# Other group sizes (3, six times 4, 3, 2 images), and gathered rows in the tile of image rows

## The chip, the cores and the metric

One core of a Trainium2 chip runs the whole program. The time is the device time of one execution in microseconds; the kernel before took 1842.83 us (median of 3 runs, 1842.61 to 1844.56). TensorE (PE) multiplies matrices, VectorE (DVE) and ScalarE (ACT) work on rows of 128 partitions, GpSimd (POOL) does elementwise work and issues indirect transfers, SyncE (SP) issues transfers.

## What is computed

32 images of 3 x 224 x 224 become 196 patch embeddings of width 256 each (patches of 16 x 16, a matrix, a bias, position rows). 128 text rows are appended, so each image has S = 324 rows. Then

```
h = concat([patches(x) @ W_embed + b_embed + pos_embed, txt])
h = h + attention(layernorm(h))      # 8 heads, decay mask, group norm, gate, W2
h = h + experts(layernorm(h))
```

Attention has no softmax: scores times a decay that falls with distance, applied to the values, normalised per head, added to a gate (`gated * sigmoid(gated)`), and projected. The expert layer has 8 experts with a hidden width of 1024. In each image each expert chooses CAP = 81 of the 324 rows, those with the greatest probability (softmax over experts); its output for a row is that probability times w2(gelu(w1 x)), added to the row.

## The kernel before

**Stages of an image.** Attention of image i is a list of steps `("attn", i, p)`, p from 0 to 12: embedding (0), transposing the normalised rows (1), q (2), gate and routing logits (3), state (4), scores (5, 6), applying them to the values (7, the retention, L770), rows per head (8), transposing back (9), output projection (10), and second norm, whose rows go to a DRAM scratch as two 16-bit halves (11, 12). `first_norm`, `post` and `second_norm` on VectorE stand between them. `keep_clock` (L816) puts matmuls with no use between the steps of the first images, up to the first window.

**Groups.** `SIZES` (L49) splits the images into 9 groups; before: 2, seven times 4, 2. `FIRST` gives each group's first image, `GROUP` the group and place of an image. The experts work on one group at a time. Expert number e (0 to 71) means expert e % 8 of group e // 8; it gathers 81 rows of each image of the group, so its matmuls stream SIZES x 81 columns: 162 or 324. Each has 48 matmuls for w1 (`first`, L898, L914) and 48 for w2 (`second`, L919, L936): three products of 16-bit halves. ScalarE makes the Gelu (L1062), ScalarE or VectorE the high half of the result (L1070, L1441), VectorE the low half (`split`, L1432, L1445). The gathered rows `xg` are turned by TensorE (L894) and copied by VectorE (L1430). The results are turned back (`turn_back`, L947), weighed (L1090), and scattered onto the output (L1601), in chunks of up to 128 rows: 2 for 162 rows, 3 for 324.

**Routing of a group.** When its last image is normalised: softmax (`soft`, `exp`, `prob`), transposing the probabilities (L866), then 11 rounds on VectorE that find the 8 greatest each (`choose`, L1391 to L1394), then `topk`, `index` (transpose at L880, copy at L1415) and `fetch` (L1586), which issues one gather per image and expert on GpSimd.

**Order.** `plan` (L325) writes one list of steps that all engines follow in order. The attention steps are the front; their gaps (`GAP`) say how much expert work may come between. A window begins at a step for which `opens` (L296) is true: at the second image of each group from the second group on, after step 7 for group 1 and after step 12 for the others, and at ("rest",), which is behind the routing of the last group. In a window the expert steps of the group before (`parts`) are spread evenly over the gaps of the front, and what is left is put at the window's end. So with the sizes before, the windows open at images 3, 7, 11, 15, 19, 23, 27, 31 and at the end.

```
def opens(step):

    if step[0] != "attn" or GROUP[step[1]][0] == 0 or GROUP[step[1]][1] != 1:
        return step[0] == "rest"
    return step[2] == (12 if calm(GROUP[step[1]][0] - 1) else 7)
```

**Weights.** Expert weights arrive as 32-bit numbers and are split into 16-bit halves once, beside the attention of images 0 to 3 (experts 0 and 1, and the maxima of expert 2) and beside the experts of group 0 (2 to 7), by `prepare_steps` (L252): maximum (L1454, VectorE), an all-reduce over partitions (L1623, GpSimd), scales (L1465 to L1475), high half (L1122, ScalarE), low half (L1481, VectorE). The halves go to a scratch in DRAM, from which all later groups load them (L979). Four buffers `raw` take the 32-bit halves: three in `raw3`, the fourth in a hole of `h1`, the tile of hidden results, which group 0 leaves free with its two images.

**Tiles.** `xt` and `xe` hold the image rows of one image, `xe` only on partitions 96 to 127; `xg` has its own tile, on partitions 0 to 80.

Of the kernel before, what the change touches and what calls it, by code (L numbers as in the profile page):

```python
# [21 lines left out]
F32 = mybir.dt.float32  # L22
F16 = mybir.dt.float16
# [7 lines left out]
P = 128  # L31
# [7 lines left out]
D = 256  # L39
# [6 lines left out]
FO = FF // P  # L46
CAP = 2 * S // NE
PAD = CAP + 1
SIZES = (2, 4, 4, 4, 4, 4, 4, 4, 2)  # L49
NG = len(SIZES)  # L50
G = max(SIZES)
FIRST = tuple(sum(SIZES[:g]) for g in range(NG + 1))
GROUP = tuple((g, s) for g in range(NG) for s in range(SIZES[g]))
NX = NG * NE
SL = G * CAP
# [16 lines left out]
WH = DH * FF  # L72
# [15 lines left out]
C_ROW = C_ID + P  # L88
ROW_SIZES = tuple(sorted(set(SIZES)))
C_ALL = C_ROW + len(ROW_SIZES)  # L90
# [13 lines left out]
def chunks(g):  # L104

    n = SIZES[g] * CAP
    return tuple((k0, min(P, n - k0)) for k0 in range(0, n, P))
# [245 lines left out]
def build(nc, x, txt, We, be, pos, Wq, Wk, Wv, W1, W2, gnw, gnb, gate, w1, w2, const, out):  # L353
    ctx = ExitStack()
    with ctx:
        def sb(name, shape, dt=F32):
            return ctx.enter_context(nc.sbuf_tensor(name, shape, dt))
# [38 lines left out]

        xt = sb("xt", [P, SIDE, WPIX])
        xe = sb("xe", [P, SIDE, WPIX])
        h = sb("h", [P, 2, 3, D])
        h2 = sb("h2", [P, 2, 3, D])  # L400
        st = sb("st", [P, 3, 6])
# [51 lines left out]
        gs = sb("gs", [P, 2, NE, NC])  # L453
        y = sb("y", [P, 2, NC, D])

        xg = sb("xg", [P, 2, G, 2 * D], F16)
        xin = sb("xin", [P, 2, DH, 2, SL], F16)
        wr = sb("wr", [P, 2, 2, 2, WH], F16)
        yT = sb("yT", [P, DH, SL])
        h1f = sb("h1f", [P, NH, 2, SL])  # L460
        h1 = sb("h1", [P, 2, 2, FO, SL], F16)
        raw3 = sb("raw3", [P, 3, WH])

        holes = h1[:, :, :, :, :].rearrange("p e k f n -> p e (k f n)").bitcast(F32)
        raw = [raw3[:, k, :].rearrange("p (a b) -> p a b", a=2) for k in range(3)]
        raw.append(holes[:, :, FO * SL // 2:FO * SL // 2 + WH // 2])

        def half_of(n, k):  # L470

# [1204 lines left out]
```

How the kernel before makes its waits and increments, by code:

```python
            @block.sync  # L558
# [26 lines left out]
                def place(g):  # L585
                    rows, per = NE * SIZES[g], SIZES[g] * CAP
                    sp.wait_ge(c_pick, g + 1)
                    if g:
                        sp.wait_ge(d_tail, 16 * pieces(NE * g) // NE)
                    sp.dma_start(scr_slot[0:rows * CAP].rearrange("(r k) t -> r (k t)", r=rows),
                                 pack[0:rows, :, :].rearrange("r k t -> r (k t)")).then_inc(d_c2, 16)
                    sp.wait_ge(d_c2, 16 * (g + 1))
                    if g == 0:
                        sp.wait_ge(c_slot0, 1)
                    if g >= 2:
                        sp.wait_ge(c_slout, g - 1)
                        sp.wait_ge(c_gs, gains(NE * (g - 1) - 1))
                    by_slot = scr_slot[0:rows * CAP].rearrange("(e k) t -> e k t", e=NE)
                    with nc.allow_non_contiguous_dma(reason="two words per slot"):
                        for c, (k0, n) in enumerate(chunks(g)):
                            sp.dma_start(slot[0:n, g % 2, :, c, :], by_slot[:, k0:k0 + n, :].rearrange("e k t -> k e t"))\
                                .then_inc(d_tail, 16)
# [9 lines left out]
                    if step[0] == "attn" and step[2] == 0 and step[1] + 1 < B:  # L613
                        i = step[1]
                        sp.wait_ge(M_EMB, i + 1)
                        load_image(i + 1)
# [66 lines left out]
                def fold_weights():  # L683
                    pe.wait_ge(d_cst, 16)
                    pe.wait_ge(d_weights, n_weights)
```

## Time and profile before

| | |
|---|---|
| median of 3 runs | 1842.83 us |
| the profiled execution | 1840.96 us, span 1839.2 us |
| PE, matmul busy | 1636.7 us (89%), 15178 instructions |
| DVE busy | 1306.5 us (71%) |
| ACT busy | 828.5 us (45%) |
| POOL busy | 775.2 us (42%) |
| mean granted clock of TensorE | 0.972 |
| DMA | 304.65 MB, mean 166 GB/s |

Busy shares are means over the whole span. The end of a matmul is modelled, and matmuls overlap, so PE's busy time is the time in which at least one was in flight. The granted clock is that of TensorE as a share of 2.4 GHz, over a stretch. Times in timelines are microseconds from the span's start; what stands in brackets is the idle time before the first of the instructions and what ended it.

### The profile page before, as it was taken

Reading aid. Unit: us, or ns where it says so; the run is one execution under the profiler, and the core shown is the slowest. Engines: PE = TensorE matmul, PEld = TensorE weight load, DVE = VectorE, ACT = ScalarE, POOL = GpSimd, SP = SyncE. Lnnn points to the kernel's source line nnn. Section 1 sums busy time; section 2 is a strip of 40 time slices with the busy share of each in tenths; the row PEclk is TensorE's granted clock in tenths of the full one; section 3 lists DMA queues with packets and bytes.
Section 4 is the critical chain, followed back from the end, with each engine's and each line's share of the span. In section 5 each row is a group of like instructions: output and inputs, shape, how many; then the busy total and the mean of one; then the engine's idle time right before and its main releaser. Section 6 shows DMA issues by size and latency. Waiting matters only on the chain. (4 is left out here: it accounts for less than half of the span.)

```text
span 1839.2 us, 38673 instructions
## 1 busy us (share of the span) xinstructions
PE 1636.7 (89%) x15178; PEld 1268.3 (69%) x15178; DVE 1306.5 (71%) x3459; ACT 828.5 (45%) x1566; POOL 775.2 (42%) x598
## 2 busy tenths in 40 slices
PE   3886777669999999999999999999999999899997
PEld 2553666557777677777777777777777777666676
DVE  4788788796678667876687667866787558755432
ACT  1230444344554445543455445444554444455454
POOL 0101322125443655335443654365534543376464
PEclk9998889799999999999999999999999999999999
DMA  9887598759877988787877877798878884466685
GB/s 135 166 181 133 80 217 188 147 149 179 175 172 158 191 178 167 162 172 150 180 150 146 184 178 171 161 190 180 167 160 172 163 158 139 114 181 182 163 244 146
DMA packets 215471, 304.65 MB, mean 166 GB/s; under 512 B 60643, under 2 KB 189883, under 8 KB 196859
## 3 DMA queue, kind: packets, MB, share of 16 engines
q1 hardware_dynamic: 139186, 123.86, 39.7%
q10 hardware_dynamic: 20552, 135.65, 21.9%
q0 software_dynamic: 55552, 42.68, 14.7%
q8 instruction: 120, 1.97, 0.5%
q14 instruction: 61, 0.49, 0.1%
HBM read 242.52 MB, written 59.41 MB: 164 GB/s over the span
## 5 line engine op out<-in xcount | busy, mean ns | idle before, releaser
L914 PE MATMUL pf<-xin,wr 128*128 128x324 f16 (+1 forms) x3456 | 481.1, 288 | 41.6 <-ACT h1f L1062 34.3
L1601 POOL DMA_INDIRECT out_dram<-y,slout x200 | 356.1, 1781 | 361.2 <-ACT y L1090 247.2
L936 PE MATMUL pf<-h,wr 128*128 128x324 f16 (+1 forms) x3456 | 453.4, 287 | 0.0
L914 PEld LDWEIGHTS pf<-xin,wr 128*128 128x128 f16 x3456 | 309.8, 98 | 170.9 <-ACT h1f L1062 44.7
L936 PEld LDWEIGHTS pf<-h,wr 128*128 128x128 f16 x3456 | 314.7, 98 | 107.7 <-issue 0.5
L1586 POOL DMA_INDIRECT xg<-x_split,idx x256 | 276.9, 1081 | 213.8 <-DVE idx L1415 125.0
L1062 ACT ACTIVATE h1f<-pf,wsc 128x324 f32<-128x324 f32 (+1 forms) x576 | 279.5, 497 | 177.4 <-PE pf L914 166.1
L1445 DVE SCALAR_TENSOR_TENSOR h<-h1f,wsc,h 128x648 f16<-128x648 f32 (+1 forms) x288 | 251.4, 883 | 82.1 <-ACT h L1070 77.9
L1079 ACT COPY yT<-pf 128x324 f32<-128x324 f32 (+1 forms) x144 | 57.2, 399 | 322.5 <-PE pf L936 322.5
L671 PE MATMUL pa<-we,xt 128*98 128x256 f32 x768 | 175.0, 385 | 0.0
L671 PEld LDWEIGHTS pa<-we,xt 128*98 128x98 f32 x768 | 165.9, 245 | 1.6
L1070 ACT ACTIVATE h<-h1f,wsc 128x648 f16<-128x648 f32 (+1 forms) x200 | 156.2, 781 | 6.5
L1556 POOL TENSOR_SCALAR s<-s,undo,gn 128x324 f32<-128x324 f32 x64 | 44.0, 773 | 188.0 <-DVE s L1264 181.1
L795 PE MATMUL pa<-w2g,oT 128*128 128x264 f32 (+2 forms) x512 | 98.6, 348 | 24.4 <-DVE oT L1307 24.3
L1090 ACT ACTIVATE y<-pf,gs 128x256 f32<-128x256 f32 (+1 forms) x200 | 79.5, 464 | 85.7 <-PE pf L947 84.5
L1237 DVE TENSOR_TENSOR sc<-pa,cst 98x784 f32<-98x784 f32 (+1 forms) x96 | 98.1, 1050 | 26.5 <-PE pa L755 26.4
L1441 DVE TENSOR_SCALAR h<-h1f,wsc 128x648 f16<-128x648 f32 (+1 forms) x88 | 53.8, 612 | 77.3 <-ACT h1f L1062 76.5
L1292 DVE TENSOR_REDUCE ss<-sq 128x16 f32<-128x512 f32 x64 | 32.3, 545 | 105.7 <-ACT sq L1039 105.1
L1570 POOL TENSOR_TENSOR kt<-xh,cst 98x512 f32<-98x512 f32 x32 | 43.1, 1347 | 149.9 <-DVE xh L1163 135.1
L795 PEld LDWEIGHTS pa<-w2g,oT 128*128 128x128 f32 x512 | 78.8, 199 | 36.4 <-DVE oT L1307 29.3
L1021 ACT ACTIVATE xT<-pa 128x648 f16<-128x648 f32 x32 | 22.8, 711 | 169.4 <-PE pa L679 169.4
L1561 POOL TENSOR_TENSOR xhl<-xs,xhl 128x768 f16<-128x768 f32 x32 | 67.6, 2113 | 57.1 <-ACT xhl L1055 47.1
(166 smaller groups left out, 2198.8 us busy)
## 6 DMA issues: line engine op xcount, KB each, us to landing
wr<-w_split ACTq DMA_DIRECT2D x128, 1024.0 KB, 6.7
xt<-in_x_dram SPq DMA_DIRECT2D x160, 196.0 KB
xt<-in_x_dram SPq DMA_DIRECT2D x96, 189.0 KB
w_split<-wr SPq DMA_DIRECT2D x16, 1024.0 KB, 5.9
raw<-in_L_ffn_w_dram SPq DMA_DIRECT2D x24, 512.0 KB, 9.5
xe<-in_x_dram SPq DMA_DIRECT2D x32, 196.0 KB
out_dram<-h SPq DMA_DIRECT2D x32, 196.0 KB
x_split<-xhl SPq DMA_DIRECT2D x32, 196.0 KB
```

The source lines that it names most:

```text
L671: last = pe.matmul(pa[0:HP, 0, D * c:D * (c + 1)], patches(xt, j, c), we[:, j, :], start=j == 0, stop=j == ES - 1)
L795: last = pe.matmul(pa[:, bank, o:o + d1 - d0], oT[:, hf, t0:t0 + P], w2g[:, hf, d0:d1], start=hf == 0, stop=hf == DH - 1)
L914: last = pe.matmul(pf[:, m % 2, 0:n], wr[:, e % 2, 0, wp, o:o + P], xin[:, e % 2, hf, xp, 0:n], start=k == 0, stop=k == 5)
L936: last = pe.matmul(pf[:, 2 + dh, 0:n], wr[:, e % 2, 1, wp, o:o + P], hidden(e)[:, hp, f, :], start=k == 0, stop=k == 3 * FO - 1)
L1062: act.activation(h1f[:, m // 2 % NH, m % 2, 0:n], pf[:, m % 2, 0:n], ACT.Gelu, scale=wsc[:, e % NE, 0:1])\
L1070: act.activation(hidden(e)[:, 0, f - 1:f + 1, :], h1f[:, m // 2 % NH, :, 0:n], ACT.Copy, scale=wsc[:, e % NE, 1:2]).then_inc(c_hh, 1)
L1090: act.activation(y[0:n, e % 2, c, :], pf[0:n, bank, o:o + D], ACT.Copy, scale=gs[0:n, group_of(e) % 2, e % NE, c:c + 1]).then_inc(c_y, 1)
L1237: return dve.tensor_tensor(dst, src, m, ALU.mult)
L1445: dve.scalar_tensor_tensor(hidden(e)[:, 1, f - 1:f + 1, :], pair, scale, hi, ALU.mult, ALU.subtract)\
L1561: pool.tensor_tensor(xhl[:, i % 2, :, 1, :], xs[:, :, :], xhl[:, i % 2, :, 0, :], ALU.subtract)\
L1586: pool.indirect_dma_start(out=xg[0:CAP, e % 2, s, :], out_offset=None, in_=scr_x[g % 3][0:SIZES[g] * S], in_offset=bass.IndirectOffsetOnAx ...
L1601: pool.indirect_dma_start(out=out_rows, out_offset=bass.IndirectOffsetOnAxis(ap=slout[0:n, g % 2, e % NE, c:c + 1], axis=0), in_=y[0:n, e ...
```

## The change

The sizes become 3, 4, 4, 4, 4, 4, 4, 3, 2. `FIRST` becomes 0, 3, 7, 11, 15, 19, 23, 27, 30, 32, and the windows open at images 4, 8, 12, 16, 20, 24, 28, 31 and at the end. Group 0 has three images now, so `h1` has no hole: the four weight buffers stand in one tile `raw4` of 2048 x 4 numbers of 4 bytes per partition. The 8192 bytes that it needs more come from `xg`, which becomes a view of `xe` on partitions that `xe` doesn't use. Expert matmuls of groups 0 and 7 stream 243 columns; in the tile of hidden results their rows are 243 elements of 2 bytes apart.

```diff
-SIZES = (2, 4, 4, 4, 4, 4, 4, 4, 2)
+SIZES = (3, 4, 4, 4, 4, 4, 4, 3, 2)
...
         xt = sb("xt", [P, SIDE, WPIX])
         xe = sb("xe", [P, SIDE, WPIX])
+        xg = xe[:, :, :].rearrange("p a w -> p (a w)").bitcast(F16)[:, 0:2 * G * 2 * D]\
+            .rearrange("p (e s d) -> p e s d", e=2, s=G)
...
-        xg = sb("xg", [P, 2, G, 2 * D], F16)
...
-        raw3 = sb("raw3", [P, 3, WH])
-        holes = h1[:, :, :, :, :].rearrange("p e k f n -> p e (k f n)").bitcast(F32)
-        raw = [raw3[:, k, :].rearrange("p (a b) -> p a b", a=2) for k in range(3)]
-        raw.append(holes[:, :, FO * SL // 2:FO * SL // 2 + WH // 2])
+        raw4 = sb("raw4", [P, 4, WH])
+        raw = [raw4[:, k, :].rearrange("p (a b) -> p a b", a=2) for k in range(4)]
```

## Rows read from the trace of the kernel before

**Rows 1.** Timeline of PE: first transposes of gathered rows of groups 0, 1 and 8
```profile
185.49 0.47 PE L894 MATMUL pf<-ident,xg 81*128 81x81 f16 x8
...
427.66 0.77 PE L894 MATMUL pf<-ident,xg 81*128 81x81 f16 x16 [1.49 <-DMA xg<-x_split,idx]
...
1749.24 0.31 PE L894 MATMUL pf<-ident,xg 81*128 81x81 f16 x4
```

**Rows 2.** Windows by stage, us from the span's start; the first line names the columns
```profile
core 0: us, PE busy (x) PEld busy (x) DVE busy (x) ACT busy (x) POOL busy (x), PEclk, DMA share, GB/s
0.00:185.49 185.49, 126.39 (x1008) 84.91 (x1009) 132.32 (x374) 34.56 (x54) 20.89 (x27) 0.94 0.82 152
185.49:427.66 242.17, 173.84 (x1747) 150.78 (x1743) 202.85 (x549) 106.69 (x202) 68.69 (x59) 0.87 0.74 155
427.66:1619.91 1192.25, 1142.95 (x10562) 884.70 (x10563) 875.62 (x2329) 575.28 (x1068) 557.74 (x424) 0.99 0.78 166
1619.91:1749.24 129.33, 121.04 (x949) 83.44 (x950) 65.45 (x141) 66.83 (x128) 79.26 (x58) 1.00 0.65 176
1749.24:1839.20 89.96, 72.43 (x918) 64.50 (x918) 30.28 (x69) 45.13 (x118) 48.63 (x33) 0.96 0.70 198
```

**Rows 3.** Groups of instructions of VectorE in the second stage, 185.49 to 427.66
```profile
L1481 DVE SCALAR_TENSOR_TENSOR wr<-raw,wscale,wr 128x1024 f16<-128x1024 f32 x18 | 24.2, 1362 | 0.0
...
L1445 DVE SCALAR_TENSOR_TENSOR h<-h1f,wsc,h 128x324 f16<-128x324 f32 x30 | 16.2, 546 | 0.2
```

**Rows 4.** Windows from one image's retention to the next, columns as in rows 2
```profile
57.68:93.82 36.14, 32.45 (x259) 21.36 (x258) 29.54 (x83) 11.04 (x16) 4.31 (x5) 0.95 0.75 136
93.82:132.30 38.48, 30.67 (x258) 20.89 (x257) 31.95 (x87) 11.18 (x17) 4.30 (x5) 1.00 0.86 182
132.30:185.49 53.19, 35.54 (x310) 23.54 (x310) 45.15 (x133) 6.87 (x12) 9.20 (x8) 0.87 0.68 139
```

**Rows 5.** Timeline: maxima (DVE) ahead of the first experts; the index of group 8
```profile
182.95 4.59 DVE L1454 TENSOR_REDUCE am<-raw 128x1 f32<-128x1024 f32 x4
...
188.06 0.59 PE L914 MATMUL pf<-xin,wr 128*128 128x162 f16 x6 [2.10 <-DVE xin L1430]
...
1733.83 0.24 PE L880 MATMUL pa<-cst,pack 16*81 16x16 f32 x1 [3.33 <-DVE pack L1404]
```

**Rows 6.** Groups by form, whole span: count, busy us, mean ns, idle before
```profile
L1445 DVE SCALAR_TENSOR_TENSOR h<-h1f,wsc,h 128x648 f16<-128x648 f32 x224 | 216.3, 978 | 63.6 <-ACT h L1070 60.2
...
L1445 DVE SCALAR_TENSOR_TENSOR h<-h1f,wsc,h 128x324 f16<-128x324 f32 x64 | 35.1, 551 | 18.5 <-ACT h L1070 17.6
...
L1441 DVE TENSOR_SCALAR h<-h1f,wsc 128x648 f16<-128x648 f32 x64 | 44.0, 687 | 49.7 <-ACT h1f L1062 49.4
...
L1441 DVE TENSOR_SCALAR h<-h1f,wsc 128x324 f16<-128x324 f32 x24 | 9.8, 409 | 27.7 <-ACT h1f L1062 27.1
...
L1430 DVE COPY xin<-pf 128x648 f16<-128x648 f16 x112 | 50.6, 489 | 0.0
...
L1430 DVE COPY xin<-pf 128x324 f16<-128x324 f16 x32 | 8.9, 320 | 0.9 <-PE pf L894 0.9
```

**Rows 7.** Timeline of PE: one expert's second matmuls, groups 7 and 8
```profile
1656.79 6.76 PE L936 MATMUL pf<-h,wr 128*128 128x324 f16 x48
...
1718.71 6.76 PE L936 MATMUL pf<-h,wr 128*128 128x324 f16 x48
...
1764.29 3.52 PE L936 MATMUL pf<-h,wr 128*128 128x162 f16 x48
...
1808.84 3.38 PE L936 MATMUL pf<-h,wr 128*128 128x162 f16 x46
```

**Rows 8.** Waits in the second stage: us in total, times, longest us
```profile
DVE amc L1465 <- POOL amr L1623: 7.4, 2, 4.0
...
PE pa L795 <- DVE oT L1307: 12.6, 4, 5.0
```

**Rows 9.** Windows: the last of the six windows, columns as in rows 2
```profile
1421.99:1619.91 197.92, 184.25 (x1704) 140.91 (x1705) 134.29 (x358) 93.55 (x175) 87.41 (x67) 0.98 0.64 146
```

## The prediction

> **What bounds the kernel now.** I first split the span by what TensorE does, because the share of busy time hides stages with different limits. The timeline of PE gives the marks, its transposes of the first gathered rows of a group, of which three stand in [rows 1]: expert work starts at 185.5 us, the experts of group 1 at 427.7, those of group 8 at 1749.2; by the same mark those of group 7 start at 1619.9. Between the marks lie five stages in the view of windows [rows 2]. A, to 185.5: attention of images 0 to 3, no experts. B, 242.2 us: attention of images 3 to 7 with the experts of group 0, which has two images; here VectorE is busy 202.9 of 242.2 us (84%) and TensorE 173.8 (72%), at a granted clock of 0.87. C, six windows in 1192.3 us, 198.7 each: four attention images beside four images' experts; TensorE is busy 96% of it at 0.99. D, 129.3 us: the experts of group 7 alone, beside the routing of group 8. E, 90.0 us: the experts of group 8 (two images).
>
> So C, D and E are bound by TensorE, A by the chain of one image's attention, and B by neither alone: the weights of experts 2 to 7 are prepared on VectorE there. The groups of its instructions in B say so [rows 3]: the subtraction that makes the low half of a weight (L1481) takes 24.2 us in its larger group alone, the splits of the expert results (L1445) 16.2.
>
> The profiled execution took 1840.96 us, 1839.2 of them in its span; the median of the runs is 1842.83, or 0.1% more. I sum against the span and put the difference on the median.
>
> **The change part by part.** Images and groups stay 32 and 9; TensorE's count of expert matmuls stays 72 times 96. Only the columns of each group change, and which image opens which window. A window opens at the second image of a group (`opens`), so the first opens at image 4 in place of 3, the last ones stay at image 31. Written by stage: A gets one image more, B keeps four attention images and gets a third image of experts, one of the six windows C has three attention images in place of four (images 28 to 31), D has three images of experts in place of four, E is as before.
>
> *Stage A, one more image alone.* The distances from one retention to the next in A are 36.1 us (image 0 to 1), 38.5 (1 to 2, with group 0's softmax) and 53.2 (2 to the opening, with the choice of group 0) [rows 4]. The softmax and the choice move back by one image, so a plain image is added: +36.1, bounds 38.5 (the other period) and, the same distance the other way, 34. The four maxima of expert 2's weights stay at image 3, so they no longer stand ahead of the first experts: before, they started at 182.95 and took 4.59 us of VectorE, with the first copy of gathered rows behind them, and TensorE waited 2.10 us for it [rows 5]. I take -2.3, bounds -4.8 (all of the VectorE time) and 0.
>
> *Stage B, a third image of experts.* No row shows 243 columns; the rows for 162 and 324 stand on both sides and I go half-way [rows 6]. VectorE: 32 splits by half of 978 - 551 ns, 6.8 us; 8 scalings by half of 687 - 409, 1.1; 16 copies by half of 489 - 320, 1.4; in all 9.3 us. ScalarE gets longer Gelus too, but is busy 106.7 of 242.2 us. TensorE: an expert's period is (1718.71 - 1656.79) / 4 = 15.48 us with four images and (1808.84 - 1764.29) / 5 = 8.91 with two [rows 7], so 3.28 us an image and 26.3 for eight experts. How much lands on the path? VectorE's 9.3 nearly all does, as it is idle only 39 us. In those 16% of the stage something else is late, TensorE mostly: 16% of 26.3 / 0.87 = 4.8. Together +14. The lower bound is 5: the two waits of VectorE for the all-reduce on GpSimd (7.4 us together) [rows 8] could swallow some of its new work, as could the 68 us in which TensorE has nothing to do. The upper bound is 26, all of TensorE's time. I stay nearest to VectorE's row, since it has the highest share.
>
> *Stage C, one attention image less in the last window.* A window is 198.7, its experts alone would be 8 x 15.48 = 123.8, so an image is (198.7 - 123.8) / 4 = 18.7: -18.7. The last window has more slack than the others (TensorE busy 184.3 of 197.9, against 1142.95 / 6 = 190.5 of 198.7 on average) [rows 2, 9], as there is no image 32 whose first half could fill gaps. That slack sits behind image 31 and stays; if more of it becomes late, only -16 comes back.
>
> *Stage D, three images of experts.* Eight experts by 15.48 - 12.15. For 12.15, half-way is 12.20, and the results turn back in two pieces in place of three: -26.6, bounds -24 and -28. The routing of group 8 must stay hidden: its last round ends with a wait of 3.33 us at 1733.83 and its gathered rows are used at 1749.24 without a wait [rows 1, 5]. That distance of 15.4 us shrinks in proportion to the experts to 12.1. No row gives the landing of those rows; if the distance now just covers it, up to the 3.3 us come back, and the bound of -24 holds most of that.
>
> *No cost.* The gathered rows go to partitions 0 to 80 of the tile whose partitions 96 to 127 hold image rows; no wait is added for it, and the transfers are the same. The fourth weight buffer replaces a hole of the same size; its loads wait for nothing else than before. There are 192 scatters in place of 200, on a GpSimd that is busy 79.3 of 129.3 us at most [rows 2] and ends nothing. One more column of constants is 512 bytes.
>
> Sum: 36.1 - 2.3 + 14 - 18.7 - 26.6 = **+2.5 us**, so 1842.8 + 2.5 = 1845.3. Put differently: an image is moved from a place where it costs 18.7 to one where it costs 36.1, and an expert image from one where it costs 26.6 to one where it costs about 14. The two nearly balance.
>
> **A rule of the skill against a row.** TensorE got a clock of 0.87 in B at a busy share of 72%, and 1.00 from image 1 to image 2 at 80% [rows 2, 4]. With the third image B would come to (173.8 + 26.3) / 256 = 78%. The Trainium skill (TensorE: Matmul & The Clock Gate, section Part 1: The HAM clock gate) says that the clock is full after busy stretches and half after idle ones. By it, B's clock would rise; 13% of 174 us of TensorE time, 16% of it on the path, would give back 3.6 us, for 1841.7. The row of image 3, 0.87 at 67% [rows 4], agrees with that. I keep this as part of the first rival and not in the sum, as the idle time in B comes in lumps (four waits for the output projection, the longest 5.0 us [rows 8]) that a third image doesn't remove.
>
> **The rivals.** First, *faster*: stage B swallows the third image. For it: TensorE is idle 68 us there, the clock can recover, and VectorE waits for GpSimd. Against it: VectorE's own new work is 9.3 us at 84% busy. B then grows by 5: 36.1 - 2.3 + 5 - 18.7 - 26.6 = -6.5, for 1836.3. It counts as faster when B grows by under 7.8. Chance 0.20.
>
> Second, *slower*: in-order TensorE. The expert matmuls of B stand in fixed order ahead of the attention steps on TensorE, and each attention step releases VectorE, whose result the next one needs. Then the third image lengthens the chain itself and not only the stretches where VectorE is idle; at the half clock it costs twice. B grows by 26 and the time is 1857.3. For it: TensorE waited for VectorE 12.6 us before the output projection alone [rows 8], in a stage where VectorE is nearly full; neither has much slack of its own. Against it: those same waits are room for it. It decides from B growing by more than 15.2. Chance 0.33.
>
> Third: 243 columns of 2-byte elements make every second row of the hidden tile start 2 bytes past a multiple of 4, which no matmul's moving operand does here. If such rows stream no faster than 324 columns, D gives back nothing (26.6) and B costs another 5 to 26: 1877 to 1898. Nothing in the profile speaks for it. Chance 0.04. That the change is not what it says is nearly excluded: the sizes alone set columns and windows.
>
> **How the numbers follow.** The forecast has 0.43. What this kernel's measurement can tell from no change is about 0.2%, 3.7 us: the forecast and its neighbours from 1839.1 to 1846.5 are that case. Faster is the first rival, 0.20; slower are the second and third, 0.37. The range goes from 1836 to 1857, which leaves out the far parts of the first two rivals and the third.
>
> **What would show it.** The first transposes of gathered rows should come at about 220 us (185.5 + 34 to 36); the stage from there to the experts of group 1 should last 256; the next five windows 198.7 each; the last window 179; the one with group 7's experts 103, with an expert's period of 12.1 to 12.2; the end 90. VectorE should be busy about 212 us in stage B. I am wrong if B grows by less than 8 or more than 20, if a period with 243 columns isn't half-way, or if the last window doesn't shrink by an image because the attention chain or group 7's routing ends it.

## The result and the profile after

The changed kernel took 1835.37 us (median of 7 runs, 1831.93 to 1841.86), the kernel before 1842.83 (7 runs, 1839.81 to 1848.28). The ratio is 0.9946, interval 0.993 to 0.9962: it became faster by some 10 us (7.5 by the medians), and the forecast of 1845.3 was wrong in sign. The time is that of the first rival (1836.3).

The profiled execution took 1833.83 us, its span 1832.0. In the changed kernel all lines behind L400 stand one lower (L1445 became L1444, L894 became L893), and the gathered rows bear the name `xe`. First the windows by stage of the kernel after, columns as in [rows 2], with the last of the six windows by itself (fourth row; before it is [rows 9]):

```profile
0.00:222.24 222.24, 161.18 (x1266) 107.92 (x1266) 155.75 (x443) 41.48 (x66) 27.12 (x34) 0.94 0.78 141
222.24:466.77 244.53, 191.08 (x1778) 162.75 (x1775) 207.90 (x543) 113.88 (x199) 73.80 (x63) 0.92 0.76 160
466.77:1457.11 990.34, 957.58 (x8859) 742.16 (x8860) 741.38 (x1976) 482.50 (x895) 469.14 (x358) 1.00 0.81 171
1457.11:1638.95 181.84, 168.24 (x1498) 126.06 (x1499) 114.98 (x292) 87.08 (x163) 85.42 (x64) 0.97 0.59 144
1638.95:1744.51 105.56, 96.69 (x902) 81.86 (x903) 55.78 (x140) 56.26 (x121) 57.94 (x42) 0.98 0.73 203
1744.51:1832.00 87.49, 70.66 (x916) 64.30 (x916) 29.94 (x69) 44.37 (x117) 45.45 (x31) 0.95 0.70 202
```

Stage A grew by 36.8 us, the last window shrank by 16.1, stage D by 23.8. All that is within 3 us of the forecast. The second row is the surprise: stage B takes 244.5 us with three images of experts, where two took 242.2 [rows 2]. TensorE got 17 us more to do there, VectorE 5, and the stage grew by 2.4.

The timeline of PE gives the marks, which answer to [rows 1], and the period of an expert of group 7, which answers to [rows 7]:

```profile
222.24 0.62 PE L893 MATMUL pf<-ident,xe 81*128 81x81 f16 x12
223.47 0.80 PE L913 MATMUL pf<-xin,wr 128*128 128x243 f16 x6 [0.61 <-DVE xin L1429]
...
1670.60 5.19 PE L935 MATMUL pf<-h,wr 128*128 128x243 f16 x48
...
1706.77 5.20 PE L935 MATMUL pf<-h,wr 128*128 128x243 f16 x48
...
1744.51 0.61 PE L893 MATMUL pf<-ident,xe 81*128 81x81 f16 x8 [0.27 <-ACT h1f L1061]
```

The period is (1706.77 - 1670.60) / 3 = 12.06 us, half-way between 15.48 and 8.91 but for 0.14. TensorE's wait for the first copy of gathered rows fell from 2.10 us [rows 5] to 0.61, as the maxima no longer stand ahead of it. Group 8's rows still come in time: nothing waits for them at 1744.51.

VectorE's groups by form in the kernel after show what 243 columns cost (two slots of 243 are 486 elements). The first row is of stage B alone and answers to [rows 3]; the other two are of the whole span and stand between those of [rows 6]:

```profile
L1444 DVE SCALAR_TENSOR_TENSOR h<-h1f,wsc,h 128x486 f16<-128x486 f32 x29 | 21.4, 743 | 0.2
...
L1429 DVE COPY xin<-pf 128x486 f16<-128x486 f16 x32 | 11.7, 407 | 2.9 <-PE pf L893 2.9
L1440 DVE TENSOR_SCALAR h<-h1f,wsc 128x486 f16<-128x486 f32 x24 | 11.4, 473 | 31.1 <-ACT h1f L1061 31.1
```

### The profile page after: what moved, and what is told of

Read it like the earlier page. It is cut to its first block and busy times, and to the rows that moved or that the text cites. A ratio compares the mean times of both kernels' runs of the same rounds, so it can differ in the third digit from the quotient of the medians.

```text
span 1832.0 us, 38726 instructions
## 1 busy us (share of the span) xinstructions
PE 1645.4 (90%) x15213; PEld 1285.0 (70%) x15213; DVE 1305.7 (71%) x3459; ACT 825.6 (45%) x1558; POOL 758.9 (41%) x590
## 5 line engine op out<-in xcount | busy, mean ns | idle before, releaser
L913 PE MATMUL pf<-xin,wr 128*128 128x324 f16 (+2 forms) x3456 | 480.3, 287 | 40.6 <-ACT h1f L1061 35.6
L1600 POOL DMA_INDIRECT out_dram<-y,slout x192 | 343.0, 1787 | 364.8 <-ACT y L1089 251.5
L935 PE MATMUL pf<-h,wr 128*128 128x324 f16 (+2 forms) x3456 | 453.4, 287 | 1.8 <-DVE h L1444 1.8
L935 PEld LDWEIGHTS pf<-h,wr 128*128 128x128 f16 x3456 | 322.7, 98 | 101.7 <-issue 2.4
L1585 POOL DMA_INDIRECT xe<-x_split,idx x256 | 274.7, 1073 | 219.2 <-DVE idx L1414 124.7
L1061 ACT ACTIVATE h1f<-pf,wsc 128x324 f32<-128x324 f32 (+2 forms) x576 | 278.7, 497 | 161.8 <-PE pf L913 150.8
L1444 DVE SCALAR_TENSOR_TENSOR h<-h1f,wsc,h 128x648 f16<-128x648 f32 (+2 forms) x288 | 249.1, 876 | 71.1 <-ACT h L1069 67.3
L1078 ACT COPY yT<-pf 128x324 f32<-128x324 f32 (+2 forms) x144 | 57.2, 398 | 332.8 <-PE pf L935 332.8
L1069 ACT ACTIVATE h<-h1f,wsc 128x648 f16<-128x648 f32 (+2 forms) x200 | 157.3, 787 | 6.5
L1440 DVE TENSOR_SCALAR h<-h1f,wsc 128x648 f16<-128x648 f32 (+2 forms) x88 | 58.6, 666 | 71.2 <-ACT h1f L1061 70.6
```

The lines of the kernel that those rows point to most:

```text
L913: last = pe.matmul(pf[:, m % 2, 0:n], wr[:, e % 2, 0, wp, o:o + P], xin[:, e % 2, hf, xp, 0:n], start=k == 0, stop=k == 5)
L935: last = pe.matmul(pf[:, 2 + dh, 0:n], wr[:, e % 2, 1, wp, o:o + P], hidden(e)[:, hp, f, :], start=k == 0, stop=k == 3 * FO - 1)
L1061: act.activation(h1f[:, m // 2 % NH, m % 2, 0:n], pf[:, m % 2, 0:n], ACT.Gelu, scale=wsc[:, e % NE, 0:1])\
L1069: act.activation(hidden(e)[:, 0, f - 1:f + 1, :], h1f[:, m // 2 % NH, :, 0:n], ACT.Copy, scale=wsc[:, e % NE, 1:2]).then_inc(c_hh, 1)
L1444: dve.scalar_tensor_tensor(hidden(e)[:, 1, f - 1:f + 1, :], pair, scale, hi, ALU.mult, ALU.subtract)\
L1585: pool.indirect_dma_start(out=xg[0:CAP, e % 2, s, :], out_offset=None, in_=scr_x[g % 3][0:SIZES[g] * S], in_offset=bass.IndirectOffsetOnAx ...
```

## The experiments

One table first, since all readings use it. For each kernel it gives the lengths of the stages in its one profile, cut at the same marks (the first transposes of gathered rows of a group). "B busy" is TensorE's and VectorE's busy time in stage B, "clock" the clock granted there. The five windows ahead of the last one are summed.

| kernel | A | B | B busy PE / DVE | clock | five windows | last window | D | E |
|---|---|---|---|---|---|---|---|---|
| before | 185.5 | 242.2 | 173.8 / 202.9 | 0.87 | 994.3 | 197.9 | 129.3 | 90.0 |
| before_again | 187.8 | 241.3 | 171.2 / 203.6 | 0.89 | 991.2 | 200.0 | 132.1 | 89.2 |
| tiles_only | 187.1 | 243.8 | 176.2 / 203.6 | 0.86 | 990.6 | 199.9 | 132.1 | 96.4 |
| tail33 | 187.6 | 245.9 | 177.9 / 203.3 | 0.86 | 998.2 | 181.8 | 113.4 | 111.8 |
| b_dve | 187.8 | 244.6 | 176.4 / 206.5 | 0.85 | 995.8 | 197.8 | 132.4 | 91.2 |
| b_dve4 | 186.6 | 252.6 | 176.7 / 215.0 | 0.86 | 996.3 | 197.7 | 131.2 | 93.5 |
| b_pe | 190.8 | 241.5 | 188.7 / 205.3 | 0.93 | 989.5 | 200.7 | 132.2 | 88.7 |
| b_pe_again | 186.2 | 247.5 | 197.3 / 205.2 | 0.89 | 990.1 | 199.9 | 132.6 | 88.8 |
| b_pe2 | 187.8 | 252.2 | 211.1 / 202.0 | 0.94 | 995.4 | 200.2 | 132.0 | 89.2 |
| b_both | 185.3 | 255.8 | 197.6 / 215.7 | 0.89 | 994.6 | 200.7 | 131.5 | 89.8 |
| b_fill | 187.1 | 244.2 | 183.9 / 202.4 | 0.90 | 989.0 | 200.5 | 132.2 | 89.1 |
| after | 222.2 | 244.5 | 191.1 / 207.9 | 0.92 | 990.3 | 181.8 | 105.6 | 87.5 |
| after_again | 218.6 | 248.8 | 193.6 / 207.8 | 0.90 | 990.1 | 181.9 | 105.6 | 87.4 |
| max_at4 | 219.7 | 248.9 | 195.9 / 210.3 | 0.90 | 990.5 | 181.8 | 105.5 | 86.9 |
| a_pe4 | 220.3 | 250.5 | 210.5 / 208.6 | 0.94 | 990.8 | 180.1 | 105.6 | 87.6 |
| a_fill | 222.4 | 249.2 | 205.9 / 208.2 | 0.94 | 993.5 | 180.6 | 105.5 | 91.6 |
| a_tail33 | 218.6 | 245.3 | 190.9 / 208.0 | 0.92 | - | 159.4 | 111.2 | 112.0 |
| last4 | 220.1 | 248.0 | 194.5 / 208.1 | 0.90 | - | 160.9 | 135.0 | 143.8 |
| first44 | 255.7 | 256.2 | 210.4 / 214.5 | 0.95 | - | 162.4 | 102.1 | 86.6 |

A stage of one and the same program differs by 2 to 6 us from profile to profile, so only means over several rows, or the timed ratios, carry small differences. A ratio is the time of a kernel's runs over that of runs of the kernel before made in the same set; what stands in brackets behind it is its 95% interval. The theory at the start of the experiments: TensorE's share of the third image falls into the waits that it had in B, and only VectorE's share is paid. The rivals: the in-order chain pays for both; the higher clock pays TensorE's share back; or the gain isn't in B at all.

**before_again and after_again**, the two kernels unchanged, for a second profile of each.

> The kernel before once more, for the scatter of its stages. All theories: the marks (first transposes of gathered rows of groups 0 and 1) are 242.2 us apart as in the first profile. If the distance differs by more than 3 us from that, the growth of only 2.4 us that the changed kernel showed there (244.5) says little, and I need more profiles before I explain anything.

> The changed kernel once more, for the scatter of its stages. Theory room: the second stage is again 242 to 246 us (before, in four profiles with the same front: 241.3, 242.2, 241.5 with more matmuls, 245.9), so that its growth is 1 to 3 us and not the 14 of the forecast. The first stage is 34 to 35 us longer than the 187.9 that the five profiles with two images in group 0 have on average.

They took 1844.46 and 1834.15 us in one run each. Stage B came out at 241.3 and 248.8; the second lies outside the 242 to 246 that I had expected, and A, 30.8 us longer than in before_again, below its 34 to 35. One profile isn't enough for either. With tiles_only, tail33, a_tail33 and last4, which leave A and B as they are, there are four profiles of B with each front: mean 243.3 with two images (241.3 to 245.9), 246.6 with three (244.5 to 248.8). The third image costs B 3.3 us, not 14; by the scatter of the eight profiles that is 3.3 give or take 3.5.

**tiles_only**: the tiles of the change with the sizes of before.

```diff
...
-        xg = sb("xg", [P, 2, G, 2 * D], F16)
...
-        raw3 = sb("raw3", [P, 3, WH])
-        holes = h1[:, :, :, :, :].rearrange("p e k f n -> p e (k f n)").bitcast(F32)
...
+        raw4 = sb("raw4", [P, 4, WH])
...
```

> The changed kernel's tiles (gathered rows in the tile of image rows, four weight buffers in one tile) with the sizes of before. Theory sizes (the tiles change no time, all of it comes from the sizes): ratio to before 1.000, 0.998 to 1.002. Rival tiles (the hole of the hidden tile, or the gathered rows' own place, cost something): 0.997 or less, or 1.003 or more, and a change in the second stage.

Ratio to before 1.0007 (0.9989 to 1.0025). Gathered rows in the tile of image rows and a fourth buffer outside `h1` cost nothing that shows within 0.2%, as forecast; the difference comes from the sizes.

**max_at4**: in the kernel after, the maxima of expert 2 stand in front of the first experts again.

```diff
-    put(("attn", 3, 6), "reduce", 2, 0, 0, 1)
-    put(("attn", 3, 6), "reduce", 2, 1, 0, 1)
+    put(("attn", 4, 6), "reduce", 2, 0, 0, 1)
+    put(("attn", 4, 6), "reduce", 2, 1, 0, 1)
```

> The changed kernel, with the four maxima of expert 2's weights put back to the place they had against the first experts (step 6 of image 4, just ahead of the opening). This is the term of -2.3 us of my forecast (bounds -4.8 and 0). If it was right, TensorE again waits about 2.1 us for the first copy of gathered rows and the kernel is 2 to 3 us slower than the changed one; if VectorE's 4.6 us all count, 4 to 5; if image 3 has no room for them either, 0.

The wait came back, in the timeline of PE of max_at4:

```profile
222.44 0.80 PE L913 MATMUL pf<-xin,wr 128*128 128x243 f16 x6 [2.12 <-DVE xin L1429]
```

The time didn't, as far as it can be told: ratio 0.9941 (0.9922 to 0.996) against 0.9946. The 2.3 us of the term are 0.12%, less than these intervals, so the timed runs can't tell them from none. Stage B is 2.3 us above the mean of three-image profiles (248.9 against 246.6) in the one profile, and single profiles differ by more. Whether the term of -2.3 is right stays open.

**b_pe and b_pe_again**: the kernel before with half as many expert matmuls again in group 0, which is what a third image adds in columns. The repeats are overwritten, so the result stays the same. Twice the same kernel, in two sets of runs.

```diff
+                            for _ in range(3 if e < NE and k == 0 else 0):
+                                pe.matmul(pf[:, m % 2, 0:n], wr[:, e % 2, 0, wp, o:o + P], xin[:, e % 2, hf, xp, 0:n],
+                                          start=True, stop=True)
...
+                            for _ in range(12 if e < NE and k == 0 else 0):
+                                pe.matmul(pf[:, 2 + dh, 0:n], wr[:, e % 2, 1, wp, o:o + P],
+                                          hidden(e)[:, hp, f, :], start=True, stop=True)
```

> The kernel before, with TensorE's share of a third image alone: the experts of group 0 issue 144 matmuls in place of 96 (repeats that are overwritten), VectorE and ScalarE do what they did. Theory room (the third image's matmuls fit into the 68 us in which TensorE is idle in the second stage, which VectorE bounds): the stage grows by 0 to 3 us from 242. Theory clock (the fuller TensorE keeps 2.4 GHz, and what attention gains by it gives back the cost): the granted clock of the stage goes from 0.87 to over 0.90 and the stage shrinks by 2 to 7 us. Rival chain (my forecast's second rival, matmuls in order lengthen the attention chain): it grows by 10 to 26.

> The kernel before with TensorE's share of a third image alone, measured again for a narrower interval: its first profile had a second stage of 241.5 us, no longer than before, but its ratio was 1.0024 (1.0000 to 1.0047). Theory room: the stage is again 241 to 246 us and the ratio 1.000 to 1.002. Rival (the matmuls do cost on average, 4 us): ratio 1.002 to 1.004 and a second stage of 246 to 250.

Stage B in the windows of b_pe, then of b_pe_again (columns as in [rows 2], here and in the fences below):

```profile
190.80:432.30 241.50, 188.65 (x2107) 169.30 (x2104) 205.28 (x550) 107.68 (x203) 71.18 (x59) 0.93 0.76 159
```

```profile
186.20:433.70 247.50, 197.34 (x2106) 176.54 (x2102) 205.18 (x551) 108.50 (x204) 70.79 (x59) 0.89 0.74 156
```

TensorE was busy 14 to 23 us more than in before's four profiles (mean 174.8), the stage grew by -1.8 and +4.2. By the timed runs the whole kernel lost 0.24% (0 to 0.47) and 0.31% (0.12 to 0.5), some 5 us. So TensorE's share alone isn't quite free, but far from the 26 us of the chain. The second set fell where I had put the rival, that the matmuls do cost some 4 us (ratio 1.002 to 1.004, stage 246 to 250), and not where free matmuls would have it. The repeats aren't quite a third image: they stand in lumps, 3 or 12 in front of the first real product of an accumulation, where an image's longer products are spread evenly. The two rows hold something else: the same program ran at a clock of 0.93 and at 0.89, and the stage was 6 us longer at the lower one. That doesn't say which of the two is the cause.

**b_pe2**: twice as many (6 and 24 repeats), so 192 matmuls an expert.

> The kernel before, with group 0's matmuls doubled (192 in place of 96 per expert, the repeats overwritten): TensorE's share of four images, the rest for two. Theory room (TensorE waits 69 us in the second stage, 52 with one half more): the wait falls to about 35 us and the stage still takes 241 to 246 us. Theory clock (a fuller TensorE keeps the full clock, which is what pays for the added work): the clock goes above 0.95 and the stage gets shorter than 240. Rival chain: the added matmuls now lie on the attention chain, 250 us or more.

The stage grew by 8.9 us to 252.2, the kernel by 0.49% (0.29 to 0.69). TensorE was busy 36 us more (211.1), so the waits took in most of it, but their room is finite. By the stage this is the rival's case, 250 us or more.

**b_dve and b_dve4**: the kernel before with VectorE's splits and copies of group 0 in pieces. In b_dve each is in two, in b_dve4 the splits are in four; the diff is that of b_dve4.

```diff
...
-                    dve.scalar_tensor_tensor(hidden(e)[:, 1, f - 1:f + 1, :], pair, scale, hi, ALU.mult, ALU.subtract)\
-                        .then_inc(c_hl, 1)
+                    rows = ((0, 1), (1, 2)) if e < NE else ((0, 2),)
+                    cut = (0, CAP, n) if e < NE else (0, n)
+                    for r0, r1 in rows:
+                        for n0, n1 in zip(cut, cut[1:]):
+                            last = dve.scalar_tensor_tensor(hidden(e)[:, 1, f - 1 + r0:f - 1 + r1, n0:n1], pair[:, r0:r1, n0:n1],
+                                                            scale, hi[:, r0:r1, n0:n1], ALU.mult, ALU.subtract)
+                    last.then_inc(c_hl, 1)
```

> The kernel before, with VectorE's share of a third image alone: in group 0 each split of a result pair and each copy of gathered rows is made in two instructions in place of one, which adds some 48 times 0.15 to 0.2 us, 7 to 10 us of VectorE in the second stage. Theory room (VectorE bounds the stage): the stage grows by 6 to 10 us from 242, as its added busy time. Theory clock: the same growth, with no clock gained, so that it is longer than the changed kernel's 244.5. Rival slack (neither engine's added work is on the path; idle time is enough for both): it grows by less than 3.

> The kernel before with VectorE's share of a third image alone, at its right size: each split of a result pair in four instructions and each copy in two, by the first try's 0.07 us per added instruction some 8 us in the second stage (the first try had added only 3.3). Theory VectorE: the stage grows by 4 to 8 us over the 243.3 of four profiles, ratio 1.002 to 1.005. Rival slack: growth under 2 us, ratio under 1.002.

b_dve made VectorE busy only 3.2 us longer (206.5 against a mean of 203.3) and the stage 1.3; its ratio is 1.0033 (1.0015 to 1.005), 6 us, which is more than the one profile shows. The pieces had added less VectorE time than the 7 to 10 us that were meant, so it decides little. b_dve4 is the clearer one, in its windows:

```profile
186.60:439.20 252.60, 176.69 (x1746) 153.54 (x1742) 215.02 (x646) 105.65 (x200) 67.79 (x58) 0.86 0.71 150
```

VectorE was busy 11.7 us longer, and the stage grew by 9.3: 0.8 us for each. With TensorE as before, this is the price of VectorE's time in B as one profile has it. Stage and ratio both lie above what I had expected (4 to 8 us, 1.002 to 1.005). The whole kernel lost 0.9% (0.61 to 1.19), 16.6 us; of the 7 beyond stage B the profile shows 3.6 in the five windows and 3 in E, where no code is changed, and 3 less in the other stages together. So the timed runs leave room for a price well above 0.8, and the cause of what is beyond stage B stays open.

**b_both**: b_pe and b_dve4 together.

> The kernel before with both: 144 matmuls per expert of group 0 and VectorE's added instructions. It stands for a third image in the second stage. If the two shares don't add (room): as b_dve4 alone, the stage grows by 4 to 8 us, ratio 1.002 to 1.005. If they add (chain; my forecast's +14 = VectorE 9.3 and TensorE 4.8): +10 to +16, ratio 1.006 to 1.009.

```profile
185.30:441.10 255.80, 197.62 (x2106) 177.32 (x2102) 215.66 (x654) 107.27 (x202) 70.02 (x59) 0.89 0.73 151
```

The ratio is 1.0083 (1.0058 to 1.0109), that of b_dve4 alone (1.009); the stage was 3.2 us longer. 21 us of TensorE work beside a longer VectorE cost nothing that the timed runs show, and 3 us by the stage; the two intervals would still hide some 5 us. Against the kernel before, the stage grew by 12.5 us, and that and the ratio lie in the range that I had given to shares that add. I had worked out that range with a VectorE price that was too low: b_dve4 alone, with 11.7 us more of VectorE where the third image brought 4.7, takes 9.3 of the 12.5 us and the whole of the ratio. What TensorE adds is read against b_dve4, and there it is small.

**b_fill and a_fill**: the clock by itself. In front of 14 of group 0's first products, those whose next work on TensorE is an attention step that waits for VectorE, stand 12 repeats. In b_fill it is the kernel before, in a_fill the kernel after.

```diff
+                    for _ in range(extra):
+                        pe.matmul(pf[:, m % 2, 0:n], wr[:, e % 2, 0, 0, P * f:P * (f + 1)], xin[:, e % 2, 0, 0, 0:n],
+                                  start=True, stop=True)
...
+                        late = nxt[0] == "attn" and nxt[2] in (3, 5, 6, 7, 10)
+                        first(*step[1:], 12 if late and step[1] < NE else 0)
```

> The kernel before, with 12 repeated matmuls (overwritten by the real ones, so nothing of the result changes) in front of 14 of group 0's first products, those whose next work on TensorE is an attention step that stage B shows waiting for VectorE (q, scores, values, output projection). 168 repeats of 162 columns are some 14 us of TensorE, put where it waits. What is to be told apart: whether the clock pays in stage B. If only VectorE's time counts (the stage was VectorE's busy time plus 36 to 43 us in sixteen of seventeen profiles), the stage stays at 241 to 246 us whatever clock it shows, ratio 0.999 to 1.002. If the clock pays (two profiles of one kernel read 241.5 us at 0.93 and 247.5 at 0.89), it rises from 0.87 to 0.91 or more here and the stage falls to 236 to 240, ratio 0.996 to 0.999. If the later Gelus count, the stage grows by 5 or more, ratio 1.003 or more.

> The same 12 repeats in front of the same 14 products, in the kernel after (243 columns, some 18 us of TensorE). If only VectorE's time counts and the waits still have room: stage B 244 to 249 us, ratio to the kernel before 0.993 to 0.997. If the clock pays: stage 240 to 243 at a clock of 0.94 or more, ratio 0.990 to 0.993. If the room is used up: stage 250 or more, ratio 0.997 or more.

Windows of b_fill, then of a_fill:

```profile
187.10:431.30 244.20, 183.92 (x1915) 162.38 (x1911) 202.35 (x544) 106.02 (x200) 67.80 (x58) 0.90 0.74 154
```

```profile
222.40:471.60 249.20, 205.94 (x1947) 176.44 (x1944) 208.24 (x543) 114.44 (x200) 74.43 (x63) 0.94 0.75 158
```

In b_fill TensorE was busy 9 us more than the mean of before, the clock rose from 0.87 to 0.90, and the stage (244.2) and the kernel (0.9993, 0.9979 to 1.0007) stayed what they were. The waits took the repeats in, and the clock rose without a gain: the clock theory wanted a stage of 236 to 240. But the interval leaves room for a gain of 0.21%, 3.9 us, and a gain by the clock that the repeats used up again can't be excluded: 168 repeats are 12.3 us at the rate of a product in [rows 7] (3.52 us for 48), and the busy time rose by 9, so by an estimate some 3 us came back through the higher clock and were filled again. In a_fill, where the third image already lies in the waits, the same repeats raised the clock to 0.94 and the ratio from 0.9946 to 0.9984 (0.9965 to 1.0004): with three images, what is added to TensorE is no longer free. By the ratio this is the case of used-up room (0.997 or more), by the stage not quite (249.2, where I had put 250 or more): the stage shows 2.6 us of those 7, E another 4, where no code is changed.

**a_pe4**: the kernel after with 128 in place of 96 matmuls an expert in group 0, the columns of a fourth image.

```diff
+                            for _ in range(2 if e < NE and k == 0 else 0):
...
+                            for _ in range(8 if e < NE and k == 0 else 0):
```

> The changed kernel, with TensorE's share of a fourth image in group 0 alone (128 matmuls in place of 96, repeats overwritten). With a real fourth image the second stage took 256 us against 246 on average with three. Theory VectorE (that growth is VectorE's 7 us and what follows from it): with the matmuls alone the stage stays at 244 to 249 us. Theory room used up (it is TensorE's 26 us): it grows to 252 to 258.

Stage B came out at 250.5 us, 3.9 above the mean of three-image profiles, between the ranges of the two theories, with TensorE busy 210.5 us and VectorE as it was. The ratio is 0.9961 (0.9937 to 0.9984), some 3 us slower than the changed kernel, within the intervals. A fourth image's matmuls, another 26 us by the period of an expert, cost about 4.

**first44**: a real fourth image, `SIZES = (4, 4, 4, 4, 4, 4, 3, 3, 2)`.

> The changed kernel with sizes six times 4, 3, 3, 2: a fourth image in group 0. Theory room (matmuls of an expert image cost nothing in the second stage as long as TensorE idles there, 53 us left; only VectorE's 7 us count): first stage +34.4, second +3 to +7, the rest -42.6, in all -1 to -5 us against the changed kernel, ratio to before 0.992 to 0.994. Rival (the room is used up, the fourth image costs its 26 us): +18 us, ratio 1.004.

Ratio 0.9976 (0.9962 to 0.999), so slower than three, and between the two theories. The fourth image costs B 9.6 us (256.2) where the third cost 3.3: VectorE got 6.6 us more, which at 0.8 is 5.3, and the 3.9 of a_pe4 for TensorE alone make up nearly all of the rest.

**tail33**: the front of before, with `SIZES = (2, 4, 4, 4, 4, 4, 4, 3, 3)`.

> The kernel before with sizes 2, six times 4, 3, 3: the front is untouched, only the end is cut otherwise. By the table of stages: the last window loses one attention image (-16.1), the stage of group 7's experts goes from 4 to 3 images of experts but gets image 31's attention (-27.4 + 18.7), the end has three images of experts in place of two (+25.2): in all +0.4 us, ratio 1.000. Theory conservation (the end only moves work of a bound TensorE; the whole gain of the change comes from the front): within 0.2% of before. Rival (groups of 3 are better in themselves at the end, by fewer stalls on ScalarE): faster by 3 us or more.

It was faster by 0.67% (ratio 0.9933, 0.9912 to 0.9954), where I had worked out no change. The stages say where. The last window, D and E of tail33:

```profile
1431.80:1613.60 181.80, 174.41 (x1566) 132.99 (x1567) 126.39 (x329) 90.23 (x168) 89.20 (x67) 0.99 0.68 157
1613.60:1727.10 113.50, 105.33 (x1041) 89.07 (x1042) 65.92 (x171) 60.23 (x128) 61.42 (x44) 0.98 0.69 195
1727.10:1838.90 111.80, 98.03 (x948) 85.37 (x948) 37.65 (x69) 52.45 (x117) 53.38 (x37) 0.98 0.61 168
```

TensorE is busy 377.8 us in the three, in before 184.3 + 121.0 + 72.4 = 377.7 [rows 2, 9]. The work is the same; its idle time fell from 39.5 to 29.3 us: 6.3 of the 10 in the last window, 3.8 in the last group, 0.1 in D.

In before, the second half of image 31's attention stands at the end of the last window, without another image's first half beside it; in tail33 the window of group 7 opens at image 30, and that half stands beside group 7's experts. The timeline of PE shows it at the place where TensorE comes to the transpose of group 7's choice (`index`, L880). In before it waits there for VectorE, which is busy with the last rounds of the choice and the norm of the heads; in tail33 it embeds the next image (L671) in the same time and doesn't wait. First before, then the two rows of tail33:

```profile
1605.04 0.31 PE L880 MATMUL pa<-cst,pack 32*81 32x32 f32 x1 [4.68 <-DVE sq L1298]
```

```profile
1575.64 5.40 PE L671 MATMUL pa<-we,xt 128*98 128x256 f32 x24
1580.97 0.25 PE L880 MATMUL pa<-cst,pack 24*81 24x24 f32 x1
```

In the last group TensorE waits for ScalarE's Gelu (L1062) before the products for w1 (L914), longer in all with two images than with three. These are the waits of E, us in total, times, longest, in before and in tail33:

```profile
PE pf L914 <- ACT h1f L1062: 5.0, 15, 0.7
```

```profile
PE pf L914 <- ACT h1f L1062: 1.9, 7, 0.3
```

So the missing first half accounts for 4.7 us, and the waits for ScalarE, the rival's idea, for 3.1.

**a_tail33**: both ends together, `SIZES = (3, 4, 4, 4, 4, 4, 3, 3, 3)`.

> The changed kernel with sizes 3, five times 4, 3, 3, 3. The kernel before with its end at 3, 3 lost 10 us of TensorE's idle time in the last three stages (39.5 to 29.3) with the same busy time: 6.3 in the last window, 3.7 in the last group. Theory fill (the last window idles since no image follows image 31, and a last group of 2 idles on ScalarE; a last group of 3 mends both): by stages 792 + 181 + 155.5 + 113.4 + 111.8 = 1354 against 1365 of the changed kernel, 11 us less, ratio to before 0.988. Rival (the two savings overlap, the 3 at group 7 has given it already): within 2 us of the changed kernel, 0.994.

1822.54 us, ratio 0.9886 (0.987 to 0.9903): the best version, and faster than both kernels. 0.9946 x 0.9933 = 0.988, so the two gains add.

**last4**: a large last group, `SIZES = (3, 4, 4, 4, 4, 3, 3, 3, 4)`.

> The changed kernel with sizes 3, 4, 4, 4, 4, 3, 3, 3, 4. Theory fill (the time that a window without a next image loses is won back by putting attention beside the experts of group 7): images 30 and 31 and the routing of the last group run beside 96 us of group 7's experts, in 130 us if TensorE ends them; the rest is moved, not saved: ratio to before 0.985 to 0.990, as with 3, 3, 3 at the end. Rival (two attention chains of 36 us and then the routing end that stage, 145 us or more, with TensorE idle): 0.993 or more.

1834.03 us, ratio 0.9936 (0.9908 to 0.9964): no faster than the changed kernel, and slower than a_tail33. Its end, where only experts run, grew to 143.8 us, and D, now with the attention of images 30 and 31 beside group 7, to 135.0, near the 130 of the theory. TensorE is idle 39.1 us in the last three stages, 32.9 in a_tail33. What the end at 3, 3, 3 saved isn't kept; the ratio is that of the rival.

## Why the prediction was wrong

The sum by its terms, in means over the kernels that leave a stage as it is: with the sizes of before ten profiles for the last four terms, eleven for A, four for B; with those of after five, seven and four. max_at4 is among the seven, though it changes where four maxima stand; without it the mean of A is 0.1 higher.

| term | forecast | measured | |
|---|---|---|---|
| A: one image, maxima moved | 36.1 - 2.3 = 33.8 | 187.2 to 220.3 = +33.0 | close, by another way |
| B: third image of experts | +14 | 243.3 to 246.6 = +3.3 | **failed** |
| five windows | 0 | 992.7 to 991.0 = -1.7 | within the scatter |
| last window: an image less | -18.7 | 199.5 to 181.2 = -18.3 | right |
| D: three images of experts | -26.6 | 131.8 to 105.6 = -26.2 | right |
| E | 0 | 90.6 to 88.2 = -2.4 | small, not explained |
| sum | +2.5 | -12.3 | |

The timed ratio is -10 us (-7 to -13), so the terms account for it. Stage B is 10.7 of the 14.8 us between forecast and measured sum; the other misses are 2.4 us or less each. That A comes so close is luck in part: the wait for the first copy of gathered rows lies behind the mark, so what the moved maxima save falls into B (1.5 us of wait), and in A the last period, between the retentions of the last two images ahead of the first window, is 52 to 53 us with the sizes of before and 49 with three images, in max_at4 too. Why it is shorter stays open.

**The step that failed** is "VectorE's 9.3 nearly all does [land on the path] ... in those 16% of the stage something else is late, TensorE mostly: 4.8. Together +14". It has three errors.

TensorE's 4.8 can't be found in B. I took the time in which VectorE is idle as time in which TensorE, mostly, is late. The waits of VectorE say otherwise: of its 39.3 idle us in before, TensorE ended 12.3, ScalarE 12.3 and GpSimd 7.4, and 7.4 were pauses under 0.15 us. In means over the four profiles with each front, TensorE's part rose from 12.1 to 13.0 us with the third image. VectorE's idle time in B is made of hand-overs, and it hardly answers to TensorE: stage length less VectorE's busy time is 39.3 us in before, 36.6 in after, 41.8 in b_fill, 40.1 in b_both, and between 36.2 and 42.6 in 18 of the 19 profiles, while TensorE's busy time in them goes from 171 to 210.5 us. Only b_pe2 (50.2) leaves this band. TensorE's own new time was smaller than I had it, too: busy time rose by 17.7 us in the four-profile means (174.8 to 192.5) where I had 26.3. Eight periods grew by 8 x (12.06 - 8.91) = 25.2 at nearly full clock; busy time by granted clock rose from 152 to 175 us, so by an estimate the missing 7 or so are attention's matmuls at the higher clock. The new matmuls lay in the waits of TensorE for VectorE; those before the output projection, before [rows 8], read so after:

```profile
PE pa L794 <- DVE oT L1306: 9.8, 3, 4.6
```

All waits of TensorE in B together fell from 68.0 to 53.1 us (59.9 in b_fill, 43.1 in a_fill). I had named both this room (68 us) and these waits, as arguments for the first rival and for the lower bound, and gave them a chance of 0.20.

VectorE's 9.3 was too large. Half-way between two forms gave too much: the scaling of 486 elements takes 473 ns, not 548, and the split grew by 197 ns (743 in this stage against 546 for 324 elements [rows 3]), not by 214. By forms it is 32 x 0.197 + 8 x 0.064 + 16 x 0.087 = 8.2 us.

And the maxima were counted in the wrong stage. They began 2.5 us ahead of the mark [rows 5], so about half of their 4.6 us had stood in B. Moved to image 3, they left room there. VectorE's busy time in B rose by only 4.7 us (203.3 to 208.0 in four profiles each). Its groups in B, before and after, say the same: splits +5.2 us, copies +1.3, scalings +0.5, maxima -2.3. The last splits of group 0 lie behind the mark, so B holds 29 or 30 of the 32.

At the 0.8 of b_dve4 the 4.7 us are 3.7, against 3.3 measured, and nothing shows of TensorE. That it is nothing isn't shown: the 0.8 is one profile's, the mean growth of B is uncertain by 3.5 us, and TensorE's share alone, as repeats, cost the whole kernel some 5 us in the timed runs (b_pe, b_pe_again), which is the size of my 4.8. What is shown is that both shares together came to a quarter of the 14, and by the scatter to half of it at most.

**The clock.** TensorE was granted 0.86 to 0.89 in B with two images and 0.90 to 0.92 with three, at a busy share of 71 to 72% and 78%. By the Trainium skill (TensorE: Matmul & The Clock Gate, section Part 1: The HAM clock gate) the clock is full after busy stretches. These rows agree: it rose with the work. I had said that the lumps of idle time would keep it down; that was wrong. The 3.6 us that I worked out for it are another matter: b_fill had most of that rise, and no gain showed, though its interval would hold 3.9. How much of the third image the higher clock paid for is not separated from what the waits took in. Open is also why one program's profiles differ together in clock and in stage B (b_pe and b_pe_again; after and after_again).

**The rivals.** The first, B swallowing the third image, is what happened, at +3.3 for the +5 that it was given. The second, the in-order chain with +26, falls as a price with b_pe and b_both; a part of it shows from the next image on (b_pe2 +8.9, a_pe4 +3.9), and stays far from 26 an image. The third falls with the period of 12.06 us: of the rows that the 48 second products stream, every second starts 2 bytes past a multiple of 4, and they take 5.19 us. The tiles were rightly costed at nothing (tiles_only); the term of -2.3 is too small to be tested by max_at4.

**The slack behind image 31** was rightly said to stay with this change (TensorE idle 13.6 us in the last window, 13.7 before [rows 9]). That it could be had by other sizes I didn't see, and tail33 is worth as much as the change itself.

## What to carry to other kernels

Where, as here, one in-order engine is busy 84% and the other waits for it in many small pieces, what is added to the second costs little until its waits are full, and what is added to the first costs most of its time: cost them apart, look up in the waits of the first which engine ends them, and don't spread a share of the second over the first's idle time. The room is found by filling it: repeats of half a load cost some 5 us of 26 here, repeats of a full load 9 us of 52. And before groups are resized, look at what stands alone at the end of a pipeline of images: half an image's attention with nothing beside it cost a wait of 4.7 us, and a last group of two images 3 us of waits for ScalarE; other sizes took both away without removing any work.

## What the runs showed of the hardware

- The granted clock rose with what was put into TensorE's waits (0.87, 0.90 in b_fill, 0.94 in b_pe2 and a_fill), but in a stretch where VectorE is busy 84% that gave no time back that the timed runs could see (0.9993, 0.9979 to 1.0007, for b_fill).
- Matmuls of 243 columns of 2-byte elements, every second of which starts its moving row on an odd multiple of 2 bytes, showed no loss for it: 48 in 5.19 us, half-way between the others, against 6.76 for 324 columns and 3.52 for 162 [rows 7].
- Cutting a VectorE instruction in two costs little when the pieces follow at once: the splits of 324 elements, 546 ns each, made 16.2 us [rows 3]; in b_dve 58 pieces of 162, 379 ns each, made 19.4 and not 22.0, as the durations of neighbours overlap.
